# A two-layer metaformer on eight cores: layer 0's front by chunks, expert rows looked up by slot, and window attention with alternating head groups

## The chip, the cores and the metric

The kernel runs on the 8 cores of one Trainium2 chip, one program for all of them. The metric is the device time in microseconds (us) of the slowest core. Three runs of the kernel before took 1549.01, 1571.38 and 1571.48 us, median 1571.38. The engines are named as in the profile: PE (matmul), DVE (vector), ACT (scalar), POOL (general), SP (which here issues DMA transfers only).

## The reference, cut to what matters

The input is `x` of (2, 256, 48, 48): two images, 256 channels, 2304 pixels, and each pixel is a token. Two layers follow, each a convolution-like mixer and a feed-forward part, both with a residual:

```python
x = x + L0_conv(ln_c(x))      # 8 heads of 32; softmax attention over all 2304 tokens, plus a 3x3 depthwise tap; projection
t = t + L0_ffn(ln_t(t))       # 8 experts 256 -> 1024 -> 256, gelu; out = w1*y[e1] + w2*y[e2], the top 2 of a softmax router
x = x + L1_conv(ln_c(x))      # sigmoid q and k, box sums over windows of 48, 24 and 12 pixels (linear attention), projection
t = t + L1_ffn(ln_t(t))       # 8 experts 256 -> 256 -> 256, top 2 of a router, plus the tokens themselves
```

The top-2 choice depends on the data, so which rows go to which expert of layer 0 is known only on the chip.

## The kernel before, in words

Four cores share an image; each has the image turned so that its own 12 rows come first. Layer 0 is computed for all 2304 tokens on every core, layer 1's attention and feed-forward only for the core's own 576 tokens. Numbers that a float16 does not hold are kept as two float16 parts (`hi`, `lo`), and a product is three matmuls (`split_matmul`, lines 131 to 133).

The kernel is a row of blocks. In a block every engine has its own list of instructions in a fixed order, the engines wait for each other by semaphores, and the next block starts when all engines have ended theirs. At a block's start SP clears the semaphores of the block before, ahead of its own transfers (`Core.block`). In order of time the blocks are:

- loads of `x` and the constants (lines 2040 to 2066); `layer_norm` of 6 chunks of 384 tokens (line 189 means, 199 variances, 210 spreading 1/std over partitions, 247 scaling, 327 the low part); `project` (queries and keys by lines 131 to 133, values by 416 to 418), which stores to the DRAM tensors `qk_scratch` and `v_scratch`;
- `softmax_attention`: 18 units of 256 queries by 4 heads. It loads keys, queries and values back from DRAM (`load_keys`, `load_qs`, `load_values`, lines 657 to 667), first finds the row maxima of unit 0 (PE line 761 into `m_ps`, DVE line 934, 40 products of up to 512 keys), then runs scores, exponentials and sums in a written order. POOL sets constant rows of the operands first (line 1008). SP fills `x_sorted` with zeros (line 721) and, over the block, stores split expert weights into `w_scratch`;
- `project_out`, `layer_norm`, `route` (router and top 2) on the tokens;
- `dispatch`: counts tokens by expert with matmuls, gives each token two slots in a table sorted by expert (25 tiles of 256 slots, padding included), turns tokens to rows (PE line 1502, ACT line 1517), and POOL writes every row twice by indirect transfer to its slots in `x_sorted` (line 1573, 36 transfers of 128 rows; two weight loads of line 1578 lie among them);
- `sorted_experts`: 25 tiles; each loads 256 rows (SP, line 1625), 2 MB of weights of the tile's expert by an indirect transfer of POOL (line 1617, a ring of three), turns the rows (`turn`, PE line 1651), computes hidden and output products, and stores `y_sorted` (SP, line 1635). PE's order is `turn(0)`, then for each j `turn(j+1)`, `hidden_products(j)`, `output_products(j-1)`;
- `add_tokens`: POOL fetches for every token its two rows of `y_sorted` (line 1944, 36 indirect transfers, ring of 6 tiles), DVE weighs and adds them (1983, 1985), PE turns them back and adds the bias by experts (1966, 1968), DVE adds to `x_cm` (1991);
- layer 1: `layer_norm`, `project` with sigmoid gates, `window_attention` (220 steps of 192 queries by 4 heads by 128 keys in 18 phases; a phase is a head group, a window and a block of 16 columns). Phases of group 0 come first, then those of group 1. The key tile `ks` exists twice with 4 heads each; it carries 28 rows of penalties that belong to a window and block and are reloaded after each phase (line 1128). Group 1's keys are loaded into both when its turn comes (line 1122). Then `project_out`, `layer_norm`, `route` and `dense_experts` for the own tokens.

## Time and profile before

| what | us |
|---|---|
| median of three runs | 1571.38 |
| the profiled execution's own time | 1555.59 |
| its span, core 0, from the first to the last instruction | 1553.8 |
| spans of cores 0 to 3 | 1545.6 to 1553.8 |
| spans of cores 4 to 7 | 1531.0 to 1540.8 |

Busy over the span: PE 1299.4 us (84%), DVE 906.7, ACT 831.9, POOL 772.8. All rows are from the slowest core, core 0, unless a group says otherwise. In the table of stretches a row reads: the stretch, its length, then busy time and number of instructions of PE, PE's weight loads, DVE, ACT and POOL, then the granted TensorE clock (1.00 is 2.4 GHz, 0.50 is 1.2 GHz), the mean busy share of the 16 DMA engines and GB/s. In a timeline a row reads: start, duration, engine, line, operation, written tile and read tiles, shape, number merged, and in brackets how long the engine sat idle before it and what ended that.

### The profile page before, as it was taken

The numbers are of one execution on the slowest core, as the hardware profiler recorded it, in microseconds if no ns is written. First come the engines' busy times: TensorE is split into PE (matmuls) and PEld (weight loads), VectorE is DVE, ScalarE is ACT, GpSimd is POOL, SyncE is SP. The second block draws the span as 40 slices with busy tenths as digits, with TensorE's granted clock in tenths as the row PEclk, the third lists the DMA queues.
The fourth block names the chain that finished last, engine by engine and source line by source line (L and its number), as shares of the span: only waits on it lengthen the run. The fifth ranks groups of instructions, "written<-read, shape, count | busy, mean of one in ns | idle before, by whom it ended". The sixth has DMA issues, their size and how long they took to land. (4 is left out here: it accounts for less than half of the span.)

```text
span 1553.8 us, 50132 instructions; the slowest of 8 cores (1531.0 to 1553.8 us)
## 1 busy us (share of the span) xinstructions
PE 1299.4 (84%) x22127; PEld 1023.4 (66%) x22127; DVE 906.7 (58%) x1576; ACT 831.9 (54%) x1332; POOL 772.8 (50%) x543
## 2 busy tenths in 40 slices
PE   5868999999999999977509999999548479789788
PEld 4533688779767767745308988898436268787556
DVE  3437877787878877515404444454246646466468
ACT  3312788887788888833306555565015445354134
POOL 3033488888688898843450000000642399920154
PEclk9976999999999999987759999999677899899879
DMA  4259123222322322206355676664323652521030
GB/s 113 92 161 270 39 79 111 70 66 94 97 69 71 121 69 66 88 6 217 113 186 169 222 254 226 249 228 160 89 84 81 191 106 57 121 57 30 1 94 32
DMA packets 99034, 180.55 MB, mean 116 GB/s; under 512 B 12816, under 2 KB 82080, under 8 KB 93312
## 3 DMA queue, kind: packets, MB, share of 16 engines
q1 hardware_dynamic: 91760, 115.47, 25.6%
q0 software_dynamic: 7056, 61.87, 11.3%
q8 instruction: 174, 2.85, 0.8%
q14 instruction: 44, 0.36, 0.1%
HBM read 129.35 MB, written 47.85 MB: 114 GB/s over the span
## 5 line engine op out<-in xcount | busy, mean ns | idle before, releaser
L934 DVE TENSOR_REDUCE part_max<-m_ps 128x1 f32<-128x512 f32 (+1 forms) x720 | 417.9, 632 | 119.0 <-PE m_ps L761 117.1
L907 ACT ACTIVATE prob<-s_ps 128x1024 f32<-128x1024 f32 x324 | 330.7, 1025 | 101.5 <-PE s_ps L780 100.7
L1017 POOL TENSOR_TENSOR prob<-prob 128x1024 f32<-128x1024 f32 x108 | 257.0, 2386 | 121.5 <-ACT prob L907 100.7
L761 PE MATMUL m_ps<-ks,qs 96*32 96x512 f16 (+1 forms) x2880 | 280.8, 373 | 14.7 <-DMA ks<-qk_scratch 12.0
L780 PE MATMUL s_ps<-qs,ks 128*32 128x256 f16 x5184 | 231.3, 275 | 16.9 <-ACT prob L907 10.1
L792 PE MATMUL acc_ps<-prob,vs 128*32 128x256 f32 x2592 | 228.3, 382 | 1.2 <-issue 0.8
L780 PEld LDWEIGHTS s_ps<-qs,ks 128*32 128x32 f16 x5184 | 174.7, 97 | 63.3 <-ACT prob L907 15.4
L1156 PE MATMUL s_ps<-qs,ks 124*32 124x192 f16 x3520 | 138.5, 253 | 37.0 <-issue 19.2
L1236 DVE TENSOR_SCALAR kept<-s_ps 128x768 f32<-128x768 f32 x110 | 105.2, 957 | 87.8 <-PE s_ps L1156 87.8
L1698 ACT ACTIVATE h<-h_ps,tile_bias 128x256 f32<-128x256 f32 x200 | 92.0, 460 | 108.7 <-PE h_ps L133 108.0
L1215 ACT ACTIVATE kept<-s_ps 128x768 f32<-128x768 f32 x110 | 89.3, 812 | 110.3 <-PE s_ps L1156 110.3
L1156 PEld LDWEIGHTS s_ps<-qs,ks 124*32 124x32 f16 x3520 | 115.2, 99 | 46.2 <-issue 40.0
L761 PEld LDWEIGHTS m_ps<-ks,qs 96*32 96x32 f16 x2880 | 109.7, 97 | 53.9 <-DVE part_max L934 25.5
L1617 POOL DMA_INDIRECT w<-w_scratch,w_row x23 | 21.7, 943 | 243.3 <-PE y_ps L1678 237.5
L1171 PE MATMUL acc_ps<-kept,vs 128*32 128x192 f32 x1760 | 136.4, 337 | 6.8 <-issue 6.5
L792 PEld LDWEIGHTS acc_ps<-prob,vs 128*32 128x32 f32 x2592 | 105.6, 110 | 44.2 <-ACT taken_sb L845 6.3
L1727 DVE TENSOR_TENSOR hl<-h,hh 128x256 f16<-128x256 f32 x200 | 85.0, 425 | 80.3 <-ACT hh L1703 80.3
L131 PE MATMUL h_ps<-x,w 128*128 128x256 f16 x400 | 109.6, 274 | 2.9 <-DVE x L1712 2.3
L132 PE MATMUL h_ps<-x,w 128*128 128x256 f16 x400 | 109.5, 274 | 0.0
L133 PE MATMUL h_ps<-x,w 128*128 128x256 f16 x400 | 109.5, 274 | 0.0
L1678 PE MATMUL y_ps<-w,hl 128*128 128x256 f16 x400 | 109.0, 273 | 0.0
L1676 PE MATMUL y_ps<-w,hh 128*128 128x256 f16 x400 | 109.0, 273 | 0.0
(265 smaller groups left out, 2620.8 us busy)
## 6 DMA issues: line engine op xcount, KB each, us to landing
raw<-in_L_ffn_W SPq DMA_DIRECT2D x24, 1024.0 KB, 9.4
w_scratch<-parts SPq DMA_DIRECT2D x16, 1024.0 KB, 5.4
x_sorted<-zero SPq DMA_DIRECT2D x5, 1280.0 KB, 12.6
rows<-x_sorted SPq DMA_DIRECT2D x25, 256.0 KB, 9.7
y_sorted<-y SPq DMA_DIRECT2D x25, 256.0 KB, 4.2
ks<-in_penalties SPq DMA_DIRECT2D x12, 504.0 KB
ks<-qk_scratch SPq DMA_DIRECT2D x9, 576.0 KB, 9.0
v_scratch<-v_tok SPq DMA_DIRECT2D x12, 384.0 KB, 2.7
```

Source lines behind the costliest of these rows:

```text
L131: pe.matmul(out, w_hi, x_hi, start=first, stop=False)
L132: pe.matmul(out, w_hi, x_lo, start=False, stop=False)
L133: return pe.matmul(out, w_lo, x_hi, start=False, stop=last)
L761: mm = pe.matmul(m_ps[quarter * HD:(quarter + 1) * HD, n % BANKS, 0:size], qs[unit % Q_RING][0:3 * HD, h, first:first + HD], ks[unit // Q_ ...
L780: mm = pe.matmul(s_ps[i % 2][quarter * HD:(quarter + 1) * HD, h], ks[unit // Q_UNITS][:, h, first:first + HD], qs[unit % Q_RING][:, h], st ...
L792: mm = pe.matmul(acc_ps[h * HD:(h + 1) * HD, 0:QB], vs[unit // Q_UNITS][:, kt, h * HD:(h + 1) * HD], prob[:, i % PROBS, h], start=kt == 0, ...
L907: act.activation(prob[:, i % PROBS], s_ps[i % 2][:], ACT.Exp, scale=SCALE).then_inc(weighed, 1)
L934: dve.tensor_reduce(part_max[:, b, h * Q_TILES + tile, run:run + 1], m_ps[:, n % BANKS, 0:KEY_RUNS[run][1]], AX.X, ALU.max).then_inc(item_ ...
L1017: pool.tensor_tensor(prob2[:, pair % 2], prob[:, i % PROBS], prob[:, (i + 1) % PROBS], ALU.add).then_inc(paired, 1)
L1156: mm = pe.matmul(out.rearrange("p (b t) -> p b t", b=OWN_ROWS // BAND), ks[p % 2][:, h, key:key + CELL], queries_of(qs[g][:, h], block), s ...
L1171: mm = pe.matmul(acc_ps[h * HD:(h + 1) * HD, p % 2, 0:QUERIES], vs[g][:, row * CELLS + col, h * HD:(h + 1) * HD], kept[:, n % KEPT, h], st ...
L1676: pe.matmul(out, hh[:, b, m, tok], w2(j % W_RING, 0, m), start=m == 0, stop=False)
```

## The change

1. Loading, `layer_norm` and `project` of layer 0 become one block, `first_project`, that goes by chunks: `x` arrives chunk by chunk, a chunk's norm runs ahead of its projection, and while chunk c is projected SP reads group 0's keys and values of chunk c-1, and the first three query units, back into the tiles of `softmax_attention`. The constant rows are set there, in twelve memsets, two each chunk. The attention block reads only chunk 5's part (`late_in`), before the fourth product of the maxima. The zero fill of `x_sorted` is gone.
2. `dispatch` stores plain token rows (`x_rows`, six direct transfers). It makes the inverse of the slot table by matmuls of two one-hot operands: for each slot the token that it holds (`source`) and where its result goes (`target`).
3. `sorted_experts` gathers a tile's rows by `source` (two indirect transfers of 128 rows) and scatters its results by `target` (two more), all issued by POOL beside the weight load. SP issues nothing there.
4. `add_tokens` reads token rows back in order with twelve direct transfers of 384 KB; ACT scales the second row, DVE adds; the bias matmul has float16 operands.
5. `window_attention` keeps all 8 heads of `qs`, `ks` and `vs`; phases alternate between the two head groups; chunk 5's keys and values are loaded in this block, and the key rows that need them come last in each phase. Layer 1's `project` loads 8 heads in a transfer.
6. In four blocks SP clears semaphores at the end or while it has nothing else, not ahead of its transfers.

```diff
+def first_project(core, x_in, src, xh, xl, ..., keys, values, queries, rows, early_in):
+    # SP
+            load_x(0); load_weight(0); load_x(1); load_weight(1)
...
+            for c in range(NCH):
...
+                sp.dma_start(v_dram[chunk[c], :]..., v_tok[:, b]).then_inc(v_stored[b], 16)
+                if c:
+                    stores_landed(c - 1)
+                    read_group(sp, keys, values, qk_dram, v_dram, c - 1, early_in)
...
+            stores_landed(NCH - 1)
+    # PE
+            mean(0); variance(0); spread(0); mean(1)
+            for c in range(NCH):
+                queries_keys(c, 0)           # the first waits for x_low of chunk c
+                if c + 2 < NCH: mean(c + 2)
+                queries_keys(c, 1)
+                if c + 1 < NCH: variance(c + 1)
+                queries_keys(c, 2); queries_keys(c, 3)
+                if c + 1 < NCH: spread(c + 1)
+                channel_values(c, 0); token_values(c, 0); token_values(c, 1)
+                channel_values(c, 1); token_values(c, VT_END)
+    # POOL
+            for c in range(NCH):
+                if c + 3 < NCH: add_channels(c + 3)
+                if c + 1 < NCH: norm_low(c + 1)
...
+                for n in (2 * c, 2 * c + 1):
+                    operand, value = rows[n]
+                    pool.memset(operand, value).then_inc(rows_set, 1)
 def softmax_attention(...):
-            load_qs(0)
-            for h in range(QUAD):
-                load_keys(0, h)
...
+            read_group(sp, ks[0], vs[0], qk_dram, v_dram, NCH - 1, late_in)
...
-            for run in range(clear_runs):
-                sp.dma_start(cleared[run], zero[:]...).then_inc(zeros_stored, 16)
...
+                if unit == 0 and run == LATE_RUN and h == tile == 0:
+                    pe.wait_ge(late_in, 16 * GROUP_LOADS)
 def dispatch(...):
+            for c in range(NCH):
+                sp.wait_ge(rows_ready, (c + 1) * SUB)
+                sp.dma_start(rows_of(x_rows, c), token_rows[:, c * SUB:(c + 1) * SUB]).then_inc(rows_stored, 16)
...
+            for s in range(2):                      # PE, after the turning of the tokens
+                for t in range(TT):
+                    mm = pe.matmul(row_ps[:, run, s], lows[:, s, t], numbered[:, s, t], ...)
...
+            for s in range(2):                      # DVE: 900, 2304 and 900 elements on each partition
+                dve.tensor_tensor(highs[:, s], high_number[:]..., slot_high[:, s]..., ALU.is_equal)
+                dve.tensor_tensor(lows[:, s], low_number[:]..., slot_low[:, s]..., ALU.is_equal)
+                dve.tensor_tensor(numbered[:, s], highs[:, s], row_number..., ALU.mult)
...
-            for t in range(TT):                     # POOL
-                for s in range(2):
-                    pool.indirect_dma_start(x_sorted, ...slot[:, s, t:t + 1]..., rows[:, t], None)
+            pool.wait_ge(w_row_ready, 1)
+            load_weights(pool, w, w_in, w_dram, w_row, 0)
+            pool.wait_ge(source_ready, 1)
+            pool.wait_ge(rows_stored, 16 * NCH)
+            gather_rows(pool, rows, rows_in, x_rows, source, 0)
+            load_weights(pool, w, w_in, w_dram, w_row, 1)
+            gather_rows(pool, rows, rows_in, x_rows, source, 1)
 def sorted_experts(...):
+            for j in range(TILES):                  # POOL
+                if j + ROW_RING < TILES:
+                    pool.wait_ge(turned, j + 1)
+                    gather_rows(pool, rows, rows_in, x_rows, source, j + ROW_RING)
+                if j + W_RING < TILES:
+                    pool.wait_ge(y_made, HALVES * (j + 1))
+                    load_weights(pool, w, w_in, w_dram, w_row, j + W_RING)
+                pool.wait_ge(y_ready, j + 1)
+                for half in range(HALVES):
+                    pool.indirect_dma_start(y_rows, ...target[:, j, half:half + 1]..., y[:, j % 2, half], None)
 def add_tokens(...):
-                for t in range(TT):                 # POOL
-                    for s in range(2):
-                        pool.indirect_dma_start(picked[:, t % RING, s], None, y_sorted, ...slot...)
+            def fetch(c):                           # SP
+                for s in range(2):
+                    sp.dma_start(picked[:, s, c * SUB:(c + 1) * SUB], rows_of(y_rows[s * N:(s + 1) * N, :], c))
...
+            for c in range(NCH):                    # ACT: all six, then scale_second(c), three tiles each
+                act.activation(turned_weights[:, c], w_ps[0:KINDS, c % 2, 0:CH], ACT.Copy)
 def window_attention(...):
-    phases = [(g, w, block) for g in range(GROUPS) for w, block in PHASES[g]]
+    phases = [(g, w, block) for w, block in PHASES for g in range(GROUPS)]
...
-            load_keys(0, 1)
-            for band in range(BANDS):
-                load_band(sp, vs[1], v_dram, 1, band).then_inc(vs_in, 16)
+            load_chunk(sp, ks, vs, qk_dram, v_dram, NCH - 1, late_in)
             for p in range(2, len(phases)):
                 sp.wait_ge(scored, last[p - 2] + 1)
-                if phases[p - 2][0] != g:
-                    load_keys(g, p % 2)
                 load_penalties(p)
```

## Rows read from the trace of the kernel before

**Rows 1.** Stretches of core 0, one for each stage named (columns above).
```profile
15.00:47.50 32.50, 23.78 (x84) 19.26 (x85) 21.40 (x32) 15.30 (x26) 12.24 (x10) 0.96 0.17 49
47.50:100.70 53.20, 49.07 (x324) 32.31 (x324) 19.52 (x36) 18.40 (x48) 0.00 (x0) 0.95 0.42 134
100.70:134.30 33.60, 20.70 (x162) 4.59 (x162) 22.35 (x42) 0.00 (x0) 19.05 (x7) 0.50 0.83 196
134.30:677.60 543.30, 525.28 (x12258) 399.77 (x12258) 406.92 (x731) 434.97 (x524) 430.83 (x249) 0.99 0.28 87
747.30:806.00 58.70, 12.54 (x123) 11.08 (x123) 11.82 (x32) 9.88 (x19) 37.28 (x38) 0.59 0.45 152
815.00:1092.30 277.30, 273.70 (x2581) 244.76 (x2579) 128.72 (x249) 159.30 (x400) 20.70 (x22) 1.00 0.60 213
1092.30:1156.50 64.20, 28.85 (x114) 21.45 (x114) 20.78 (x49) 2.95 (x6) 37.01 (x38) 0.68 0.28 78
1243.50:1446.00 202.50, 172.92 (x5329) 154.80 (x5330) 112.38 (x120) 93.37 (x128) 121.22 (x68) 0.95 0.33 71
```

**Rows 2.** Groups by line, 0 to 110 us: busy, mean ns, idle before.
```profile
L210 PE MATMUL rstd_ps<-ident,rstd 128*128 128x128 f32 x36 | 9.4, 440 | 0.0
L189 PE MATMUL mean_ps<-both,ones 128*128 128x384 f32 x12 | 8.8, 872 | 16.0 <-POOL both L319 16.0
L199 PE MATMUL var_ps<-ones,both_squares 128*128 128x1 f32 x36 | 7.8, 333 | 1.0 <-DVE both_squares L237 1.0
L761 PE MATMUL m_ps<-ks,qs 96*32 96x512 f16 x12 | 1.5, 623 | 12.0 <-DMA ks<-qk_scratch 12.0
```

**Rows 3.** The page's transfers: count, size of one, us from issue to landing.
```profile
v_scratch<-v_tok SPq DMA_DIRECT2D x12, 384.0 KB, 2.7
```

**Rows 4.** Timeline of the dispatch and of the experts' start: POOL, PE, DVE.
```profile
752.67 1.16 POOL L1573 DMA_INDIRECT x_sorted<-rows,slot  x1 [20.42 <-ACT rows L1517]
...
806.96 0.98 POOL L1617 DMA_INDIRECT w<-w_scratch,w_row  x1 [5.72 <-DMA x_sorted<-rows,slot]
...
810.80 1.04 PE L1651 MATMUL x_ps<-ident,rows 128*128 128x128 f16 x8 [48.35 <-DMA rows<-x_sorted]
...
753.38 0.30 DVE L1554 TENSOR_TENSOR picked<-comb,hot 128x144 f32<-128x144 f32 x1
...
762.77 1.82 DVE L1565 TENSOR_REDUCE tile_bias<-bias_parts 128x200 f32<-128x1600 f32 x1
```

**Rows 5.** Experts: PE's largest wait, a weight load of POOL, and its landing.
```profile
PE h_ps L131 <- DVE x L1712: 2.3, 1, 2.3
...
944.35 0.94 POOL L1617 DMA_INDIRECT w<-w_scratch,w_row  x1 [9.99 <-PE y_ps L1678]
...
DMA to landing us min/median/max: 9.8/10.5/11.0
```

**Rows 6.** Timeline of `add_tokens`: DVE's first sum, its long wait, PE's turning.
```profile
1101.43 0.35 DVE L1983 TENSOR_SCALAR acc<-picked,slot_weight 128x256 f32<-128x256 f32 x1 [3.89 <-DMA picked<-y_sorted,slot]
...
1140.50 0.96 DVE L1991 TENSOR_TENSOR x_cm<-t_ps,x_cm 128x768 f32<-128x768 f32 x1 [17.92 <-remote]
...
1143.90 1.62 PE L1966 MATMUL t_ps<-turned_weights,b_rows 128*128 128x384 f32 x2 [16.70 <-DVE acc L1985]
1145.31 1.49 PE L1968 MATMUL t_ps<-ident,acc 128*128 128x128 f32 x6
```

**Rows 7.** Core 3, waits of ACT and DVE: us in total, times, longest.
```profile
ACT rows L1517 <- remote: 41.2, 6, 11.5
...
DVE x_cm L1991 <- remote: 25.1, 2, 16.1
```

**Rows 8.** Timeline of PE in `window_attention`: its three longest waits.
```profile
1256.28 0.35 PE L1171 MATMUL acc_ps<-kept,vs 128*32 128x192 f32 x1 [4.93 <-issue]
...
1334.71 0.51 PE L1156 MATMUL s_ps<-qs,ks 124*32 124x192 f16 x6 [5.80 <-issue]
...
1351.47 0.35 PE L1156 MATMUL s_ps<-qs,ks 124*32 124x192 f16 x7 [4.22 <-issue]
```

More of the change, by code:

```diff
@@ L86, in sem, with clear, block, _ @@
         return self.phase[-1]
+    def clear(self, sp):
+        for sem in self.before:
+            sp.sem_clear(sem)
     @contextmanager
-    def block(self):
+    def block(self, clears_itself=False):
         with self.nc.Block() as block:
-            @block.sync
-            def _(sp):
-                for sem in self.before:
-                    sp.sem_clear(sem)
+            if not clears_itself:
+                @block.sync
+                def _(sp):
+                    self.clear(sp)
             yield block
@@ L494, in _ @@
         def _(sp):
-            def load_heads(target, part, half, row, c, size):
-                span = slice(c * CH, c * CH + size)
-                sp.dma_start(target[part * HD:(part + 1) * HD, :, span],
-                             qk_dram[half, row:row + P, span].rearrange("(h r) t -> r h t", h=QUAD)).then_inc(spread, 16)
             def spread_chunk(c):
@@ L534, in _, with load_heads, load_chunk @@
                     sp.wait_ge(s, 16 * (NCH // 2))
-def load_band(sp, target, v_dram, g, band):
-    row, quarter = divmod((band - TILE_TOP // BAND) % BANDS, P // CELL)
-    return sp.dma_start(target[quarter * CELL:(quarter + 1) * CELL, row * CELLS:(row + 1) * CELLS],
-                        v_dram[band * BAND_TOKENS:(band + 1) * BAND_TOKENS, g * P:(g + 1) * P].rearrange("(j p) c -> p j c", p=CELL))
+CHUNK_BANDS = CH // BAND_TOKENS
+CHUNK_LOADS = 3 + CHUNK_BANDS
+def load_heads(sp, target, qk_dram, halves, row, at, size, loaded):
+    for part, half in enumerate(halves):
+        sp.dma_start(target[part * HD:(part + 1) * HD, :, at:at + size],
+                     qk_dram[half, row:row + C, at:at + size].rearrange("(h r) t -> r h t", h=HEADS)).then_inc(loaded, 16)
+def load_chunk(sp, keys, values, qk_dram, v_dram, c, loaded):
+    load_heads(sp, keys, qk_dram, (0, 1, 0), C, c * CH, CH, loaded)
+    for band in range(c * CHUNK_BANDS, (c + 1) * CHUNK_BANDS):
+        row, quarter = divmod((band - TILE_TOP // BAND) % BANDS, P // CELL)
+        sp.dma_start(values[quarter * CELL:(quarter + 1) * CELL, row * CELLS:(row + 1) * CELLS],
+                     v_dram[band * BAND_TOKENS:(band + 1) * BAND_TOKENS, :].rearrange("(j p) c -> p j c", p=CELL)).then_inc(loaded, 16)
 QUAD = P // HD
@@ L562 @@
 PREPARED = 2 * E
+GROUP_LOADS = 4
+EARLY_LOADS = GROUP_LOADS * (NCH - 1) + 3 * Q_RING
+LATE_RUN = min(run for run, (at, size) in enumerate(KEY_RUNS) if at + size > (NCH - 1) * CH)
 def maxima_items():
@@ L1076, in window_attention @@
     last = [max(n for n, (q, _) in enumerate(plan) if q == p) for p in range(len(phases))]
+    late = min(n for n, (_, (row, _)) in enumerate(plan) if row == LATE_ROW)
     DEN_AFTER = len(phases) - 2
@@ new lines, in _ @@
+            dve.wait_ge(source_ready, 1)
+            then(dve.tensor_scalar(second[:], row1[:, 1], 0.0, float(N), ALU.is_gt, ALU.mult))
+            then(dve.scalar_tensor_tensor(out=second[:], in0=row[:], scalar=-1.0, in1=second[:], op0=ALU.add, op1=ALU.add))
+            then(dve.tensor_scalar(spare[:], row[:], 0.0, None, ALU.is_equal))
+            then(dve.tensor_tensor(spare[:], spare[:], spare_row[:], ALU.mult))
+            then(dve.tensor_tensor(second[:], second[:], spare[:], ALU.add))
```

747 lines of the change are left out of this document (515 added, 232 removed).

## The prediction

> **What bounds the kernel now.** I read the table of stretches first, because a row of blocks has no single bound. Two long stages are PE's own: softmax attention has PE busy 525.28 of 543.30 us, the experts 273.70 of 277.30 at full clock [rows 1]. The change leaves their products alone, so nothing is won there. Four others have PE idle or at half clock: the front (15 to 134 us after a load of 15 us), the dispatch (PE 12.54 of 58.70 us, POOL 37.28), `add_tokens` (PE 28.85 of 64.20) and, less, window attention (172.92 of 202.50) [rows 1]. Then I read what ended the idle time in each. In the front PE waits 12.0 us for keys to come back from DRAM [rows 2]. In the dispatch POOL issues from 752.67 to some 801 us, 38 transfers at (801.2 - 752.7)/38 = 1.28 us each, waits 5.72 us for the last to land, and PE's 48.35 us wait ends only when the sorted rows are loaded after that [rows 4]. In `add_tokens` 36 more such issues set the pace, and DVE once waits 17.92 us [rows 6]. In window attention three waits of PE stand out, 4.93, 5.80 and 4.22 us [rows 8]; the first lies where the second copy of the keys is loaded, the other two where each copy is loaded with group 1's heads.
>
> **The sum.** It is made against the profiled execution: 1555.59 us, which is its span of 1553.8 and 1.8 around it. The median of the runs is 15.8 us higher.
>
> *A, the front.* PE's work stays: 49.07 us busy in the projection [rows 1], of which some 3 us are its start at half clock, and 9.4 + 8.8 + 7.8 = 26.0 us of norm matmuls, mostly at the half rate [rows 2]. Mixed into a stream that runs at full clock these are 26.0/2 = 13 us, five sixths of it, 10.8, after the first projection product. That product needs chunk 0: its load of 384 KB (some 4.7 us, from 2.7 us for a store of that size [rows 3] plus the issue and start), then the chain of one chunk's norm, in which each engine hands to the next: sum 1.0, mean 1.5, centring 1.0, squares 0.8, their sum 0.6, variance 1.3, root and inverse 0.5, spread 1.6, scaling 1.0, high and low 1.8, a handover of 0.1 each; 12 us, so 17 us. In each later chunk the low part now comes from POOL after ACT's high part; PE has 3.9 us of value products to cover a chain of about 4.5 us, so I add 0.8 us five times, 4 us. The projection ends at 17 + 49.1 + 10.8 + 4 = 81 us, where it ended at 97. The twelve memsets (19.05 us of POOL in the third stretch [rows 1]) lie beside PE, two in a chunk of 10 us; if that cover goes, they delay the next low part. Then the stores land (2.7 us [rows 3]) and the block ends at about 85. The early keys are there. The fourth product of the maxima waits for chunk 5's, issued at 85.2 in four transfers of 0.45 us, landed at 90; before, that product ran at 110.4. So 20 us. Bounds: 12 (PE stalls of 2.5 us a chunk) and 25 (none, and the load faster).
>
> *B, dispatch to the experts' first hidden product.* The old chain to the slots stays. Four weighing operations come ahead of the counts and cost 0.4 us, and the weight rows are made before the slots. Then DVE gets the two one-hot sets. A DVE row of 144 elements takes 0.30 us and one of 1600 takes 1.82 [rows 4], 1.04 ns an element, so 900, 2304 and 900 elements take 1.1, 2.6 and 1.1 us, twice, 9.6 us; with 0.9 us for the slot's two halves ahead, the last is ready at 764.3. The second 18 of 36 matmuls take 1.8 us more, and six small DVE operations 1.6: `source` is ready at 767.7. The token rows are stored by about 766, hidden. POOL then issues two gathers, weights 1, two gathers at 1.28 us: done at 774, and the block ends there, where it ended at 806. PE's order has `turn(1)` ahead of `hidden_products(0)`, and tile 1's gathers stand behind 2 MB of weights. If they land after them: issued at 770.5, 10.5 us [rows 5], and 1 us more, 782; `hidden_products(0)` at 783 against 814.7, a gain of 31.5. If they pass them, 36.5. I take 31.5, as both are of one queue of POOL. Bounds 26 and 37.
> The Trainium skill states (DMA: Bandwidth & Descriptors, section SWDGE vs HWDGE vs iDMA) that only one queue is allocated for the transfers which GpSimd generates, beside the queues of the other kind, with which a DMA engine alternates. By that rule the sum of this part is the 31.5; were each transfer on its own, it would be the 36.5. No row of before tells them apart.
>
> *C, the tiles themselves.* A tile takes 10.92 us. POOL's issues rise from one to five, 5 x 1.28 = 6.4 us, hidden. The weights are issued first in each burst, as before, at the output product's end; they have about 12 us and need 10.5 (11.0 at most) [rows 5]. The rows and results move from SP's queue to behind them. I cost this at nothing; cover is gone if weights come 1 us later. The last tile's two scatters and their landing are exposed: 3 us more, counted in D.
>
> *D, add_tokens.* From the last y, 1092.3: scatters and landing until 1098. SP's first two fetches land at about 1101.5, ACT's six copies of 0.5 us end at 1103.5, one scale and one sum later PE starts at 1105. A chunk cost PE two times 1.28 + 1.28 us at half rate (starts of [rows 6], 1143.90 to 1145.31 and on); the bias product falls to about a quarter, so 3.5 us. Six chunks make 21 us, the last addition and the block's end 2: 1128, against 1156.5; at full clock 1119. Twelve transfers of 384 KB, one every 2 us, stay ahead. So 28 to 37; I take 31. In this sum lies the wait of 17.92 us, of which about 13 belong to no producer: PE's product was done at 1119.8. Were that wait to come back, 18; it is the low bound.
>
> *E, window attention and its project.* The three waits, 15 us [rows 8], lose their cause: both groups' first penalties are there and ten steps precede the late rows. Phases of 6 steps, whose successor's penalties must land in 5 us, stay five in number, but lie together; I keep 13. Bounds 3 and 17. The loads after the last store leave the project's block: 2 us (0 to 4).
>
> Sum: 20 + 31.5 + 31 + 13 + 2 = 97.5, so 1555.6 - 97.5 = 1458. The runs lie between 6.6 below and 15.9 above the profiled one, so I forecast 1462. The low bounds of all make 59 (1497), the high ones 120 (1436).
>
> **Rivals.**
> 1. *Signals come late.* On core 3 ACT waits 41.2 us in six waits for tokens that PE had turned, and DVE 25.1, while POOL issues 38 and 36 indirect transfers [rows 7]; DVE of core 0 has its 17.92 [rows 6]. Nobody produced late; the signal did. The experts now carry 125 such transfers where there were 23. At the dispatch's rate, 41.2/38 = 1.08 us each, that is 135 us on PE's path, in the loop PE, ACT, DVE of `h_ps`: 1458 + 135 = 1593, slower. From 0.78 us each it eats the gain, from 1.03 it is 2% slower. Against it: 22 transfers among these tiles leave PE's largest wait at 2.3 us [rows 5], and cores 4 to 7 hardly show such waits. A mild form, 0.2 to 0.5 us each, gives 1485 to 1520.
> 2. *Half clock in the front.* The norm's matmuls are sparse, and in 15 to 47 us they ran at the half rate, though the column says 0.96 [rows 1, 2]. If the mixed stream never rises to 2.4 GHz, 57 us of PE work become 114: A turns from +20 to about -33, total 1511. Against it: the projection alone rose within 5 us.
> The Trainium skill (TensorE: Matmul & The Clock Gate, Part 1) has the clock follow how busy TensorE was of late, which allows either outcome; here only the stream's own rows can say.
> 3. *The DMA queue of POOL becomes the experts' bound.* Weights keep the DMA engines at 0.60 busy [rows 1]; if rows behind and ahead of them stretch a tile by 3.4 us, 25 x 3.4 = 85 us return: 1543, no difference that can be told. For it: only 1 us of slack. Against it: the same bytes moved before.
> 4. The early read or the gathers do not overlap (a wait on a semaphore ends later than its name says): A and B lose 25, 1487.
>
> **How the numbers follow.** The forecast's sum 0.65 (1436 to 1500), mild signals or rival 4 0.14, half clock 0.07, queue 0.06, signals at the dispatch's rate 0.05, other failures within 2% 0.03. The measurement tells about 2% from no change, 31 us: below 1540 counts as faster. Faster 0.65 + 0.14 + 0.07 = 0.86, same 0.06 + 0.03 = 0.09, slower 0.05. The range reaches from 1428, a little below all high bounds, to 1515, over the mild signals and most of rival 2.
>
> **What would show it.** A: the first attention product at 85 to 87 us, L761's wait small, projection matmuls at 0.16 us. B: POOL's first gather near 768, the first hidden product near 783, PE waiting for tile 1's rows. C: no PE wait above 3 us in the tiles, 10.9 us each. D: the last `x_cm` addition 35 us after the last y. E: no wait of 4 us in window attention. Wrong would be: "remote" waits inside the experts, a clock of 0.50 in the front, or attention stretches whose length changes.

## The result and the profile after

| | before | after |
|---|---|---|
| median of all runs shown, us | 1564.95 (4 runs) | 1484.12 (4 runs: 1468.07, 1472.68, 1495.56, 1615.71) |
| profiled execution, us | 1555.59 | 1468.07 |
| its slowest core | core 0, 1553.8 | core 5, 1466.3 |
| the same core 0 | 1553.8 | 1454.4 |

The ratio is 0.941, 95% interval 0.927 to 0.955: faster by 5.9%. (In two of the four runs cores ran at a lower TensorE clock; this ratio and all those below leave such runs out, the medians do not, which is why this one lies above the profiled run.) The forecast was 1462 with 1428 to 1515 around it.

The stretches of core 0 after the change, columns as in [rows 1]. The first three are the front to 78.5 us, just short of its last projection product (79.1), from there to the first score, and attention; then the dispatch up to POOL's last issue, the experts, `add_tokens`, window attention.

```profile
0.00:78.50 78.50, 64.68 (x402) 43.36 (x403) 35.22 (x60) 33.16 (x72) 41.18 (x41) 1.00 0.62 171
78.50:113.50 35.00, 21.34 (x170) 5.07 (x168) 22.95 (x44) 0.55 (x2) 0.00 (x0) 0.55 0.56 135
113.50:652.20 538.70, 523.33 (x12258) 391.13 (x12258) 406.55 (x731) 434.72 (x525) 430.49 (x249) 0.99 0.25 75
721.50:749.50 28.00, 14.16 (x167) 12.23 (x159) 23.73 (x53) 9.63 (x19) 6.96 (x9) 0.67 0.57 196
...
758.60:1046.90 288.30, 276.40 (x2586) 246.53 (x2583) 130.01 (x249) 159.19 (x400) 111.98 (x115) 0.99 0.71 211
1046.90:1076.40 29.50, 15.21 (x102) 13.36 (x102) 14.41 (x30) 10.30 (x24) 3.37 (x4) 0.77 0.47 170
1165.30:1338.30 173.00, 160.68 (x5288) 142.93 (x5292) 109.07 (x114) 93.11 (x127) 121.34 (x68) 0.98 0.22 52
```

Against [rows 1], the front, the dispatch, `add_tokens` and window attention are shorter. The experts are longer, 288.3 us for 277.3, and only 2.7 of those 11 us are PE's busy time: it waits.

One core is not enough here, because the slowest core changed. So every kernel is cut at the same instructions on all eight cores, with start times from each core's timeline: the first score of attention, its last value product, the experts' first hidden product and last output product, the last addition to `x_cm`, layer 1's first projection product, the first and the last score of window attention. Means over the eight cores, in us (the experts on cores 0 to 3 and 4 to 7 apart):

| stretch, up to | before | after | after again | e1 | e7 | e10 |
|---|---|---|---|---|---|---|
| first score | 132.1 | 114.1 | 114.6 | 115.1 | 115.1 | 130.9 |
| end of attention | 543.3 | 538.8 | 540.8 | 541.6 | 540.4 | 542.5 |
| first hidden product | 135.9 | 106.2 | 105.1 | 106.7 | 106.6 | 106.2 |
| last output product, cores 0-3 | 276.1 | 289.2 | 289.1 | 276.0 | 275.5 | 276.4 |
| the same, cores 4-7 | 274.6 | 293.9 | 296.5 | 288.8 | 275.1 | 275.6 |
| last addition to `x_cm` | 61.5 | 30.2 | 30.1 | 29.9 | 30.2 | 30.4 |
| layer 1's first product | 26.9 | 26.3 | 25.5 | 27.1 | 24.8 | 25.2 |
| first score, layer 1 | 59.4 | 62.9 | 62.0 | 62.0 | 62.9 | 63.1 |
| last score, layer 1 | 192.5 | 172.8 | 171.3 | 172.2 | 172.0 | 173.0 |

All stretches but one came out within 7 us of their term in the sum. The experts did not: 13 us lost on cores 0 to 3, 19 on cores 4 to 7. The experiments go for these.

### The profile page after: what moved, and what is told of

Its sections match the earlier page's. It is cut to its first block and busy times, and to the rows that moved or that the text cites. A ratio compares the mean times of both kernels' runs of the same rounds, so it can differ in the third digit from the quotient of the medians.

```text
span 1466.3 us, 50178 instructions; the slowest of 8 cores (1450.9 to 1466.3 us)
## 1 busy us (share of the span) xinstructions
PE 1277.1 (87%) x22151; PEld 996.4 (68%) x22151; DVE 905.5 (62%) x1571; ACT 842.7 (57%) x1350; POOL 811.4 (55%) x586
## 5 line engine op out<-in xcount | busy, mean ns | idle before, releaser
L1119 PE MATMUL m_ps<-ks,qs 96*32 96x512 f16 (+1 forms) x2880 | 274.6, 372 | 9.3 <-DMA vs<-v_scratch 7.4
L1137 PE MATMUL s_ps<-qs,ks 128*32 128x256 f16 x5184 | 226.6, 275 | 15.6 <-ACT prob L1264 9.0
L1149 PE MATMUL acc_ps<-prob,vs 128*32 128x256 f32 x2592 | 223.5, 382 | 1.0 <-issue 0.7
L1137 PEld LDWEIGHTS s_ps<-qs,ks 128*32 128x32 f16 x5184 | 171.5, 97 | 62.7 <-ACT prob L1264 14.7
L1496 PE MATMUL s_ps<-qs,ks 124*32 124x192 f16 x3520 | 134.4, 249 | 27.1 <-PEq L101 19.5
L1509 PE MATMUL acc_ps<-kept,vs 128*32 128x192 f32 x1760 | 132.3, 330 | 8.1 <-issue 7.2
L1496 PEld LDWEIGHTS s_ps<-qs,ks 124*32 124x32 f16 x3520 | 112.1, 97 | 37.7 <-issue 30.4
L2077 PE MATMUL y_ps<-w,hh 128*128 128x256 f16 x400 | 109.0, 272 | 5.4 <-issue 5.4
L2078 PE MATMUL y_ps<-w,hh 128*128 128x256 f16 x400 | 109.0, 272 | 1.3 <-issue 1.3
```

The costliest lines, as they stand in the source:

```text
L1119: mm = pe.matmul(m_ps[quarter * HD:(quarter + 1) * HD, n % BANKS, 0:size], qs[unit % Q_RING][0:3 * HD, h, first:first + HD], ks[unit // Q_ ...
L1137: mm = pe.matmul(s_ps[i % 2][quarter * HD:(quarter + 1) * HD, h], ks[unit // Q_UNITS][:, h, first:first + HD], qs[unit % Q_RING][:, h], st ...
L1149: mm = pe.matmul(acc_ps[h * HD:(h + 1) * HD, 0:QB], vs[unit // Q_UNITS][:, kt, h * HD:(h + 1) * HD], prob[:, i % PROBS, h], start=kt == 0, ...
L1496: mm = pe.matmul(out.rearrange("p (b t) -> p b t", b=OWN_ROWS // BAND), ks[:, g * QUAD + h, key:key + CELL], queries_of(qs[:, g * QUAD + h ...
L1509: mm = pe.matmul(acc_ps[h * HD:(h + 1) * HD, p % 2, 0:QUERIES], vs[:, row * CELLS + col, g * P + h * HD:g * P + (h + 1) * HD], kept[:, n % ...
L2077: pe.matmul(out, hh[:, b, m, tok], w2(j % W_RING, 0, m), start=m == 0, stop=False)
```

## What the trace shows of the lost time

**The last tiles.** A tile's period, from one weight issue of POOL to the next, is 10.9 us on core 0 until the last three, which take 13.1, 15.0 and 16.5. Timeline of PE on core 0, 976 to 1022 us, the instructions with an idle time before them:

```profile
977.20 0.27 PE L140 MATMUL h_ps<-x,w 128*128 128x256 f16 x1 [2.00 <-DVE x L2113]
992.18 0.27 PE L140 MATMUL h_ps<-x,w 128*128 128x256 f16 x1 [3.90 <-issue]
1007.00 0.27 PE L140 MATMUL h_ps<-x,w 128*128 128x256 f16 x1 [3.73 <-issue]
```

These are first hidden products of a tile, which need its weights. The first of them waited for its turned rows, the other two for weights. In POOL's queue the row gathers stand ahead of those weights. Time from issue to landing of the gathers (view of the tile `raw`), first 765 to 940 us, then 985 to 1047 us:

```profile
DMA to landing us min/median/max: 5.4/6.2/7.2
...
DMA to landing us min/median/max: 17.4/18.7/19.9
```

The last two gathers take three times as long for the same bytes, and the three loads of weights that POOL issues from 975 to 1003 us land 17.0 to 18.8 us later, where those of e1, below, take 9.1 to 11.0. An empty slot has `source` 0 (`max(row - 1, 0)`), so in the last tiles nearly all 256 slots ask for the same row 0. Between 970 and 1030 us 30 to 41% of the 4 KB packets of POOL's queue take over 1 us, by core, where the median is 0.16.

**Cores 4 to 7.** On cores 5 and 7 every tile ahead of these takes 11.4 to 11.7 us, on 4 and 6 many do. Their profile has a row that cores 0 to 3 lack (core 5, waits from 756 to 1053 us: total, times, longest):

```profile
ACT h L2099 <- remote: 12.0, 16, 3.2
```

Here are one tile's POOL and ACT on core 5. PE's fifth and sixth groups of hidden products started at 861.1 and 861.7 us and took 0.7 each; ACT's fifth is the one at 864.44:

```profile
858.45 0.94 POOL L1979 DMA_INDIRECT w<-w_scratch,w_row  x1 [5.69 <-PE y_ps L2079]
859.66 1.00 POOL L2032 DMA_INDIRECT y_rows<-y,target  x1 [0.27 <-issue]
860.93 0.99 POOL L2032 DMA_INDIRECT y_rows<-y,target  x1 [0.27 <-issue]
862.19 1.06 POOL L1986 DMA_INDIRECT raw<-x_rows,source  x1 [0.27 <-issue]
863.51 0.96 POOL L1986 DMA_INDIRECT raw<-x_rows,source  x1 [0.27 <-issue]
...
861.83 0.46 ACT L2099 ACTIVATE h<-h_ps,tile_bias 128x256 f32<-128x256 f32 x1
862.32 0.42 ACT L2104 ACTIVATE hh<-h 128x256 f16<-128x256 f32 x1
864.44 0.47 ACT L2099 ACTIVATE h<-h_ps,tile_bias 128x256 f32<-128x256 f32 x1 [1.70 <-PE h_ps L142]
864.95 0.42 ACT L2104 ACTIVATE hh<-h 128x256 f16<-128x256 f32 x1
865.95 0.47 ACT L2099 ACTIVATE h<-h_ps,tile_bias 128x256 f32<-128x256 f32 x1 [0.58 <-remote]
```

ACT keeps pace while POOL issues weights and scatters. It stands still while POOL issues the two row gathers, and starts again as the second ends (864.47), though PE's fifth group was done by about 862. The next signal is late too, by 0.58 us, when POOL issues nothing any more. The rows' own data did not move meanwhile: in the 18 such stalls of core 5 between 780 and 982 us (1.3 to 2.4 us each) POOL's queue moved not one of the 4 KB packets that carry rows and results; those of the gathers above moved from 865.5 us on. The kernel before has a like picture elsewhere: on core 3 POOL's burst of gathers in `add_tokens` ended at 1128.5 us, and DVE, which had waited 16.06 us for a product that PE had done at 1113.9, began at 1132.63, 4.2 us after the burst.

## The experiments

The main theory is that two things lengthen the experts: the same row read by all empty slots, and signals held back while POOL issues row gathers. The rivals are the length of POOL's queue, the load of the transfers themselves, and chance. Each run is told with its median time and the ratio to the kernel before, timed beside it, with the ratio's 95% interval.

**The changed kernel again** (no edit).

> The changed kernel unchanged, to see what of its trace repeats. In its first profile the experts' stretch (first hidden product to last y) is 287.7 us on core 0 where it was 277.2: the tiles take 10.9 us until the last three, 13 to 17 us each. Cores 5 and 7 take 11.5 us for every tile (274.1 before, 294.9 now on core 5), with ACT waiting 12.0 and 10.8 us for signals that no producer explains. Theory: the tail is in the kernel and shows again on all eight cores, 8 to 11 us each; the slow tiles belong to late signals and may sit on other cores, or on none (then those cores take 285 to 288). Rival: both are accidents of one execution, and neither repeats (277 on every core). Time about 1470 either way within 10 us.

1474.01 us, ratio 0.946 (0.938 to 0.954). The tail is there on all eight cores, cores 5 and 7 take 11.4 to 11.8 us a tile again, and ACT's late signals are again on cores 4 to 7 alone (13.5, 10.2, 9.4 and 15.5 us). Neither is an accident.

**e1, a row of its own for every empty slot.**

```diff
...
-            then(dve.tensor_scalar(spare[:], row[:], -1.0, 0.0, ALU.add, ALU.max))
+            then(dve.tensor_scalar(spare[:], row[:], 0.0, None, ALU.is_equal))
+            then(dve.tensor_tensor(spare[:], spare[:], any_row[:], ALU.mult))      # iota 1 + 17 p + 2 n
+            then(dve.scalar_tensor_tensor(out=spare[:], in0=row[:], scalar=-1.0, in1=spare[:], op0=ALU.add, op1=ALU.add))
...
```

> One edit: a slot without a token gathers a row of its own (17 times its partition plus twice its half tile) where it gathered row 0; two small DVE operations more, 0.4 us, ahead of the first gather. Theory: in the last three tiles nearly all 256 slots are empty, so all read the same row, and those gathers take 18.7 us from issue to landing where the others take 6.2; the weights behind them in the same queue come late, and PE waits 3.9, 3.7 and 0.4 us and more. With rows of their own these waits go, the experts' stretch on core 0 falls from 287.7 to 277 to 279 us, on the others by 8 to 11 us, and the time by 8 to 10 us against the changed kernel (ratio about 0.935 to before). Rival: the burst of five transfers a tile fills POOL's queue and the last weights come late for its length; then the last tiles keep 13 to 17 us and the time stays.

1471.22 us, ratio 0.942 (0.933 to 0.951). The last tiles stand out on one core of eight (15.8 us once on core 5) and take 10.9 us on cores 0 to 3. The gathers from 985 us on land like all others:

```profile
DMA to landing us min/median/max: 5.7/6.3/6.4
```

No 4 KB packet of cores 3 and 5 takes over 1 us there. Cores 0 to 3 get back the whole loss (289.2 to 276.0 us, 276.1 before). The time was to fall by 8 to 10 us. The medians lie 3 us apart and the ratios' intervals overlap, so the whole time shows neither; cores 4 to 7, of which one was the slowest core of every run, still take 288.8 us, as they lose theirs in every tile. The queue's length is out as the cause of the tail.

**e2, plain transfers for rows and results** in the experts' loop.

```diff
-                    gather_rows(pool, rows, rows_in, x_rows, source, j + ROW_RING)
...
-                    pool.indirect_dma_start(y_rows, ...target[:, j, half:half + 1]..., y[:, j % 2, half], None)
...
+                        sp.dma_start(rows[:, (j + ROW_RING) % ROW_RING, half], x_rows[at:at + P, :])...
...
+                    sp.dma_start(y_rows[at:at + P, :], y[:, j % 2, half])...
```

> In the experts' loop the gathers of tiles 4 to 24 and all results go by plain transfers of SP, rows in the order in which they lie, so the tokens are not the right ones (that part of the computation is left out); 98 indirect transfers leave the loop, the 25 of weights stay. Theory (signals come late on one die while POOL issues indirect transfers): no tile above 11.1 us on any core, no wait of ACT for a signal that nobody explains, experts' stretch 274 to 278 on all cores; with it goes the tail of the last tiles, as no row is read by all slots. Rival (the slow tiles of cores 5 and 7 come from PE or from the weights' transfer beside other transfers): 11.4 to 11.5 us stay on some cores. Time 1450 to 1460 by the theory, 1468 by the rival.

1466.11 us, ratio 0.935 (0.927 to 0.943). (Of the transfers 92 left the loop, 42 gathers and 50 scatters, not 98.) Cores 4 to 7: 279.7, 276.9, 279.9, 276.9 us, tiles of 10.9, no late signal. Cores 2 and 3 took 13.1 us for each of the first dozen tiles, at a granted clock of 0.81 where core 0 had 1.00, and are not compared. The slow tiles come from the transfers that were taken away.

**The kernel before with plain transfers** in its dispatch and in `add_tokens`.

```diff
-                    pool.indirect_dma_start(x_sorted, ...slot[:, s, t:t + 1]..., rows[:, t], None).then_inc(scattered, 16)
+                    sp.dma_start(x_sorted[at:at + P, :], rows[:, t]).then_inc(scattered, 16)
...
-                        pool.indirect_dma_start(picked[:, t % RING, s], None, y_sorted, ...slot[:, s, t:t + 1]...)...
+                        sp.dma_start(picked[:, t % RING, s], y_sorted[at:at + P, :])...
```

> The kernel before with one edit: the 36 scatters of the dispatch and the 36 gathers of add_tokens are plain transfers of SP of the same size, to and from rows in order (the sorting itself is left out). Theory (indirect transfers delay the signals of other engines): DVE's late waits in add_tokens (17.9 us at once on core 0, 25.1 in two on core 3) and ACT's of 41.2 us in the dispatch of core 3 are gone. add_tokens then takes 35 to 42 us where it took 64.2; the dispatch stores 4.7 MB at some 200 GB/s, 24 us, and the first hidden product comes 20 to 27 us earlier. Time 1500 to 1515 against 1560. Rival (the late waits come from something else that DVE and ACT share): they stay at 15 us or more on one die, add_tokens takes 50 or more, time 1525 or more.

1513.81 us, ratio 0.971 (0.964 to 0.978). `add_tokens` takes 33.6 us in the mean, less than expected, the stretch to the first hidden product 113.4 (135.9 before), and the late waits of DVE in `add_tokens` and of ACT in the dispatch are gone from all cores (two of DVE, 2.2 and 2.1 us, in the dispatch of cores 5 and 6 have no producer either). Before, `add_tokens` took 65.3 us on cores 0 to 3 and 57.8 on cores 4 to 7; here 33.7 and 33.4. So some 24 us of its length came with the 36 indirect transfers on all cores, which POOL issues one every 1.2 us, and some 7 more with the late signals, on cores 0 to 3 alone. Note that ACT's late signals in the dispatch of before (34.4 us on core 1, 41.2 on core 3) stood beside 36 scatters, not gathers.

**e3 and e4, which of the transfers.** On e1, e3 makes only the row gathers plain, e4 only the results.

> On e1: the row gathers of tiles 4 to 24 go by plain transfers of SP, in the order in which the rows lie (the choice of tokens is left out); the 50 scatters of the results and the weights stay indirect on POOL. It asks which of POOL's five transfers in a tile makes the signals late on cores 4 to 7. In the trace of core 5 ACT's late signals end at the same times as POOL's two row gathers (862.2 to 864.5 us). If it is the gathers: tiles 10.9 on cores 5 and 7, no unexplained wait of ACT, experts' stretch 274 to 278. If it is any indirect transfer, in proportion: 76 of 118 in the loop are left, tiles 11.2 to 11.3 and stretch 282 to 286 on cores 5 and 7. If it is the scatters: 11.5 as in e1.

> On e1, the other half: the results are stored in slot order by plain transfers of SP (the placing of results is left out), the row gathers and the weights stay indirect on POOL. If the gathers make the signals late: 11.5 on cores 5 and 7 as in e1. If in proportion: 11.2 to 11.3. If the scatters: 10.9, stretch 274 to 278, no unexplained wait of ACT.

e3: 1461.42 us, ratio 0.938 (0.934 to 0.941); cores 4 to 7 at 277.6, 281.7, 277.8, 276.2 us, no late signal. e4: 1463.58 us, ratio 0.936 (0.930 to 0.942); cores 4 to 7 at 285.0, 286.9, 291.4, 289.9. The tiles of e4 look otherwise than in e1 (core 5: 10.9 us for the first dozen, then 12.0), but their sum is the same, 288.3 against 288.8 in the mean. With 50 scatters left nothing is lost, with 42 gathers left all of it is: in this loop it is the row gathers, and not a price per indirect transfer.

**e7, the same gathers at another time**, on e1.

```diff
                     pool.wait_ge(turned, j + 1)
+                    pool.wait_ge(h_made, (j + 2) * MT)
                     gather_rows(pool, rows, rows_in, x_rows, source, j + ROW_RING)
```

> On e1, one wait more: POOL issues the two row gathers of tile j + 4 only after the eight hidden products of tile j + 1, where it issued them while these ran; number and kind of transfers are the same. In e3 and e4 the row gathers alone were guilty, and in e4 on core 5 two signals of PE to ACT came 1.1 and 2.1 us late, the first just as POOL's second gather ended (907.34 and 907.35 us). Theory: signals to other engines are held back while POOL issues a row gather, on cores 4 to 7, and after the hidden products none is needed for 3 us: tiles 10.9 on cores 5 and 7, experts' stretch 275 to 279 on all cores, against 284 to 296 on cores 4 to 7 in e1, time 1452 to 1460. Rival: it is the load of the transfers themselves on these cores (their data moving beside the weights), wherever they are issued; then 11.4 to 11.5 us stay, or turn up as PE waiting for rows, and the time stays at 1465 to 1471.

> e1 unchanged, as the measure for e7 on the same chip: time 1465 to 1472, cores 5 and 7 again at 11.4 to 11.5 us a tile.

e7: 1459.20 us, ratio 0.936 (0.931 to 0.942). e9, the unchanged e1 beside it: 1462.04, ratio 0.938 (0.933 to 0.943). The whole times lie too close to tell apart. The stretch does tell: in e7 the experts take 274.7 to 276.6 us on every core, in e9 275.1 in the mean on cores 0 to 3 and 281.1, 287.5, 291.2, 293.1 on cores 4 to 7. One tile of e7, core 5:

```profile
857.16 0.94 POOL L1982 DMA_INDIRECT w<-w_scratch,w_row  x1 [2.51 <-PE y_ps L2083]
858.37 1.00 POOL L2036 DMA_INDIRECT y_rows<-y,target  x1 [0.27 <-issue]
859.64 0.99 POOL L2036 DMA_INDIRECT y_rows<-y,target  x1 [0.27 <-issue]
863.35 0.99 POOL L1989 DMA_INDIRECT raw<-x_rows,source  x1 [2.73 <-PE h_ps L142]
864.61 0.96 POOL L1989 DMA_INDIRECT raw<-x_rows,source  x1 [0.27 <-issue]
...
861.61 0.47 ACT L2103 ACTIVATE h<-h_ps,tile_bias 128x256 f32<-128x256 f32 x1 [0.17 <-PE h_ps L142]
```

The same transfers move the same bytes, but their issue now lies after the hidden products, when ACT awaits no signal. ACT's fifth group, which waited 1.70 us in the changed kernel, waits 0.17. As e7 moves the data later together with the issue, it alone does not part the two; that no row packet moved in the stalls of the changed kernel does, and e3, where the same bytes went by SP and no signal was late. So it is the issue that does it, not the load. What inside the chip holds the signal, and why it is cores 4 to 7 in all kernels with gathers beside the hidden products while the dispatch and `add_tokens` of before had it on 0 to 3, is open; no run here tells.

**e5 and e8, tile 1's weights and rows one block later.** On e1 (e5) and on e7 (e8) the dispatch issues tile 0's alone; the experts' block begins with the rows of tiles 1 and 2, then the weights.

> On e1: the dispatch issues only tile 0's weights and rows; the experts' block begins with the row gathers of tiles 1 and 2, then weights 1 and 2, then rows 3. In the changed kernel POOL's last issue in the dispatch ends at 749.2 us, the transfers of tile 1 land at about 752, and the first instruction of the next block starts at 755.3 on PE and 755.8 on POOL. Theory: the end of a block waits until POOL's indirect transfers have landed, so the 2 MB of weights 1 lie on the path; without them the block ends about 6 us earlier, the first hidden product comes 4 to 6 us earlier (102 to 104 us after the last attention product instead of 107), and the time falls by 3 to 5 us. Rival: the block's end takes its time for another reason, PE's first product waits for tile 1's rows instead, and the first hidden product stays within 1.5 us of where it was, the second later by up to 5 us.

> e7 with e5's order (tile 1's weights and rows issued in the experts' block). In e5 the first hidden product came 3.8 us earlier on the mean of eight cores, and the experts' stretch was about 3 us longer on cores 0 to 3. Theory: the weights' transfers set the end, so nothing is won beside e7, within 3 us. Rival: the 3 us were given back to the late signals, and here 3 to 4 us are won against e7.

The border between the dispatch and the experts' block on core 0, of the changed kernel, then of e5:

```profile
747.65 1.82 DVE L1954 TENSOR_REDUCE tile_bias<-bias_parts 128x200 f32<-128x1600 f32 x1
748.20 0.95 POOL L1986 DMA_INDIRECT raw<-x_rows,source  x1 [0.30 <-issue]
...
755.33 1.01 PE L2052 MATMUL x_ps<-ident,raw 128*128 128x128 f16 x8 [15.82 <-PEq L101]
755.78 0.94 POOL L1979 DMA_INDIRECT w<-w_scratch,w_row  x1 [6.63 <-POOLq L101]
```

```profile
739.32 0.95 POOL L1987 DMA_INDIRECT raw<-x_rows,source  x1 [0.30 <-issue]
...
743.77 1.82 DVE L1956 TENSOR_REDUCE tile_bias<-bias_parts 128x200 f32<-128x1600 f32 x1
746.26 1.01 PE L2054 MATMUL x_ps<-ident,raw 128*128 128x128 f16 x8 [11.13 <-PEq L101]
746.71 0.95 POOL L1987 DMA_INDIRECT raw<-x_rows,source  x1 [6.44 <-POOLq L101]
...
750.67 1.03 PE L2054 MATMUL x_ps<-ident,raw 128*128 128x128 f16 x8 [3.39 <-DMA raw<-x_rows,source]
761.59 0.37 PE L140 MATMUL h_ps<-x,w 128*128 128x256 f16 x1 [2.87 <-issue]
```

POOL's idle time at the border is nearly the same on this core, 6.63 and 6.44 us, but by coincidence: two different things end the block. In the changed kernel and every variant that issues tile 1's transfers in the dispatch (ten executions, 80 cores), PE's first instruction of the new block starts 1.00 to 1.09 us after the last packet of POOL's queue has ended, while POOL's idle time goes from 6.2 to 8.9 us. In e5 and e8 (16 cores) it starts 0.67 us after DVE's last operation, the `tile_bias` of the first line, and 2.8 to 4.7 us after the last packet. So the theory of e5 holds, the block's end waits until POOL's transfers have landed; without tile 1's, DVE's tail is the last to end. The block begins 6.2 us earlier than in e1 in the mean of the eight cores. The first hidden product comes only 3.8 us earlier (102.9 against 106.7), as PE then waits 3.8 us for tile 1's rows, ahead of `turn(1)`, where it waited 1.4. Here on core 0 it waits 3.4 us for them and later 2.9 ahead of tile 1's hidden products, whose weights landed at 761.5, and the experts take 3.9 us more on cores 0 to 3. e5: 1484.09 us, ratio 0.951 (0.947 to 0.956). Its cores 4 to 7 lost more to late signals than e1's (294.7 us, 307.7 on core 5), for which I have no reason. e8: 1462.71 us, ratio 0.938 (0.932 to 0.945); the first hidden product comes 1.8 us earlier than in e7 and the experts take 4.6 us more. Nothing is won, as the theory of e8 had it.

**e6 and e10, one part undone.** e6 is e1 with the window part of the kernel before, e10 is e7 with its front.

> On e1: the window part alone undone (layer 1's projection with loads of four heads and its last loads inside the block, the two copies of the keys and the phase lists of the kernel before). By the traces window attention took 193.1 us before and 172.4 after on core 0, and the stretch from the projection's first product to the first score 59.1 before and 64.3 after. Theory: both belong to this part, so 193 and 59 come back, together 15 us more, time 1484 to 1488, ratio to before about 0.955. Rival: part of it comes from what the rest of the change moves (clocks, the cores' distance from one another when they read); then window attention stays below 188 or the projection above 62.

> On e7, the front alone undone: load, layer norm, projection and the start of attention as in the kernel before, with its zero fill of the sorted rows. By the traces the first score came at 132.1 us before and at 114.1 after on the mean of eight cores, and the attention behind it took 543.3 and 538.8. Theory: both belong to the front, so the score goes back to 130 to 133 and attention to 541 to 545, together 18 to 22 us, time 1477 to 1482, ratio about 0.950. Rival: the 4.5 us of attention belong to nothing in the front and vary from execution to execution; then attention stays at 539 to 541 and the time is 1475 to 1477.

e6: 1502.16 us, ratio 0.954 (0.949 to 0.958). Window attention 191.2 us, the stretch before it 59.7: together 16.7 us more than e1's 172.2 and 62.0. Both are this part's. e10: 1473.10 us, ratio 0.942 (0.935 to 0.949). The first score at 130.9 us, attention 542.5: 15.8 and 2.1 more than in e7, 18 in all. Some 2 of the 4.5 us that attention seemed to win belong to the front: the three profiled kernels with the old front have 542.1 to 543.3 us, ten with the new one 538.8 to 541.6 (e6 left out, as its cores 4 and 5 took 551.9 and 558.3). The rest varies between executions.

## Why the prediction held, and which steps failed

Core 0, whose execution the sum was made against, went from 1553.8 to 1454.4 us: 99.4, where the sum said 97.5. That it came so close is luck, as the errors of the terms cancel. By terms, on core 0 and in the mean of the eight cores:

| term | forecast | core 0 | mean of 8 |
|---|---|---|---|
| A, to the first score | 20 | 20.8 | 18.0 |
| B, to the first hidden product | 31.5 | 30.0 | 29.7 |
| C, the tiles | 0 | -10.5 | -16.2 |
| D, `add_tokens` | 31 | 35.1 | 31.3 |
| E, window attention | 13 | 20.7 | 19.7 |
| E, project | 2 | -5.2 | -3.5 |
| not forecast: attention, norm, rest | 0 | 8.5 | 5.3 |
| sum | 97.5 | 99.4 | 84.3 |

The mean's 84.3 is near what the metric saw, 87.5 between the two profiled executions: the gain was 10 us below the sum, inside the stated range.

**A held in its course.** First projection product at 16.6 us (17), last one at 79.1 (81), first attention product at 85.6 (85 to 87), the one that needs chunk 5 at 89.6 (90). Inside it, PE stalls 0.15 to 0.22 us a chunk, not 0.8. The wait of the maxima's line did not become small: 8.7 us where 12.0 stood in [rows 2]. "The early keys are there" missed: the block ended at about 83.5, but the last early load, chunk 4's values, was issued at 81.95 and landed at 85.5, which ends the first wait of 6.2 us; the other 2.6 are for chunk 5.

```profile
85.57 1.47 PE L1119 MATMUL m_ps<-ks,qs 96*32 96x512 f16 x12 [6.15 <-DMA vs<-v_scratch]
89.63 1.25 PE L1119 MATMUL m_ps<-ks,qs 96*32 96x512 f16 x12 [2.58 <-DMA vs<-v_scratch]
```

The half clock of rival 2 did not come. On core 0 projection products follow one another every 0.32 us until 24.1 us, and every 0.16 from 24.9 on, when the mixed stream had run with no gap since 21.0 (the column of the granted clock reads 1.00 from 16 us on and does not show this). The norm's 0.44 us to spread 1/std in [rows 2] is now 0.30. The Trainium skill (TensorE: Matmul & The Clock Gate, Part 1) ties the clock to how busy the engine was of late. The trace agrees, by the spacing of the products.

**B held, with one step wrong.** POOL's first gather started at 742.75; the forecast's 768, less the 25.5 us by which attention ended earlier, is 742.5. The first hidden product came at 758.6 against 757.5. But I let the block end with POOL's last issue and PE then wait for tile 1's rows. The block's end itself waited for them: PE's next block began at 755.3, 6.2 us after POOL's last issue had ended and 1.0 after its last packet, and the rows were there. The price was the same, the place was not. `source` was no longer the last to be ready either: POOL's first gather waited for the last store of token rows, landed at 742.0, which the forecast had called hidden. That the rows of tile 1 move behind the weights is in the transfers of core 5: those of 16 KB, weights 1, from 745 to 750 us, then those of 4 KB until 752. The Trainium skill (DMA: Bandwidth & Descriptors, section SWDGE vs HWDGE vs iDMA) has one queue allocated for GpSimd's transfers. The trace agrees, and the 31.5 was the right one of the two sums.

**C is the step that failed.** "I cost this at nothing" counted issues and bytes, and both did fit: with the contents and the moment of the gathers mended, a tile takes 10.9 us and the stretch 275.3 us (e7). Two things were missing. I never asked which row an empty slot reads; the expression `max(row - 1, 0)` stood in the diff, and 1792 of the 6400 slots are empty. "Cover is gone if weights come 1 us later" was the right warning: in the last tiles they came some 7 us later. And rival 1, late signals, came in a small form that the forecast's sum left out: cores 4 to 7 lost 19.3 us in the changed kernel where the others lost 13.1, and 12.8 more than the others when the tail is gone (288.8 against 276.0 us in e1). That is a tenth of the 135 us that the rival took from [rows 7]. "Remote" waits inside the experts were among the signs of being wrong, and they are there. In this loop the price lies not on every indirect transfer, but on a signal that is due while a row gather is issued.

**D was right in size.** A chunk costs 2.05 us, not 3.5: DVE paces it with 1.27 and 0.95 us (starts 2.06 us apart below), the bias product is short, and the clock is 0.77 where it was 0.68. PE's start came 15.4 us after the last y, not 12.7. The wait of 17.92 us in [rows 6] is gone.

```profile
1070.09 1.27 DVE L2389 SCALAR_TENSOR_TENSOR picked<-picked,token_w 128x256 f32<-128x256 f32 x3
1071.28 0.95 DVE L2395 TENSOR_TENSOR x_cm<-t_ps,x_cm 128x768 f32<-128x768 f32 x1
1072.15 1.27 DVE L2389 SCALAR_TENSOR_TENSOR picked<-picked,token_w 128x256 f32<-128x256 f32 x3
1073.33 0.96 DVE L2395 TENSOR_TENSOR x_cm<-t_ps,x_cm 128x768 f32<-128x768 f32 x1
```

**E was right as a sum, wrong in both parts.** Window attention of before, then after, core 0, from the first to the last score:

```profile
1243.50:1436.70 193.20, 164.96 (x5272) 149.35 (x5276) 108.73 (x113) 92.59 (x127) 121.22 (x68) 0.95 0.35 75
```

```profile
1165.30:1337.70 172.40, 160.08 (x5272) 142.47 (x5276) 108.74 (x113) 92.68 (x127) 121.34 (x68) 0.98 0.22 52
```

Idle time fell by 15.9 us, which is the 15 of [rows 8]. The same 5272 matmuls also got 4.9 us shorter, as the clock rose from 0.95 to 0.98: a long wait costs its length and then half clock behind it (in the kernel before, the 6 us from each of the three waits' ends have a granted clock of 0.72, 0.68 and 0.72). The projection before it loses what I had counted as won. Its last stretch, of before from 1232 us and after from 1150 us on:

```profile
1232.00:1237.00 5.00, 0.00 (x0) 0.00 (x0) 2.98 (x5) 0.22 (x1) 0.00 (x0) 0.57 0.49 154
1237.00:1243.00 6.00, 0.00 (x0) 0.00 (x0) 0.00 (x0) 0.00 (x0) 0.00 (x0) 0.50 0.72 190
```

```profile
1150.00:1155.00 5.00, 0.00 (x0) 0.00 (x0) 2.46 (x5) 0.22 (x1) 0.00 (x0) 0.50 1.12 238
1155.00:1160.00 5.00, 0.00 (x0) 0.00 (x0) 0.00 (x0) 0.00 (x0) 0.00 (x0) 0.50 1.10 266
```

The 8-head loads carry twice the bytes. The DMA engines, 0.49 to 0.72 busy before, are full for these ten us, the last loads land at 1164.8, and the first score starts at 1165.3.

**A version without the loss.** e7, that is the changed kernel with rows of their own for empty slots and the gathers after the hidden products: 1459.20 us, ratio 0.936 (0.931 to 0.942) to the kernel before; the changed kernel had 0.941 (0.927 to 0.955) and 0.946 (0.938 to 0.954). It beats the kernel before clearly. Against the changed kernel the intervals overlap; there the experts' stretch speaks for it, 275.3 us against 291.6 in the mean of eight cores.

## What to carry to other kernels

When a transfer takes its addresses from a table, ask what the unused entries point to: let them name different rows. When POOL issues gathers inside a tight loop of other engines, put the issue where no engine awaits a signal, and read the stretches of all cores, as the slowest may be another than before. A block whose last work is POOL's transfers ends after they have landed, so count that landing and not the issue. And price a wait of PE with the slower products behind it.

## What the hardware showed unexpectedly

- Gathers of 128 rows in which nearly all name the same row landed after 17.4 and 19.9 us in place of 6.2 (median), and held up the 2 MB behind them; with different rows the median was 6.3.
- Signals from PE to ACT came late while POOL issued a row gather (0.95 to 1.06 us each), mostly by 1 to 2 us, on cores 4 to 7 in every kernel that issued them during the hidden products. Scatters of the same size and gathers of 16 KB a partition, issued in the same loop, did it on no core; but beside the 36 scatters in the dispatch of before ACT waited 41.2 us for such signals on core 3.
- On 80 cores of ten executions the block after the dispatch began 1.00 to 1.09 us after the last packet of POOL's queue; where that queue was empty earlier (16 cores), 0.67 us after DVE's last operation.
